# Roots of K and of the first query pair on ScalarE, the first pair turned into two PSUM banks, and the next two pairs prepared behind its first exponentials

## What was changed

- In layers 1 and 2 the inverse square roots of K's sums and of pair 0's sums are taken together on ScalarE, as exp(-0.5 ln s + ln LIFT), over one tile `lead`, and then refined by one Newton step of three small VectorE instructions. K's high halves are written by one ScalarE copy.
- Pair 0's turned second head goes to another PSUM bank; ScalarE copies the first head, VectorE the second, and `qB` of pair 0 is copied in two halves; scores of the second head wait for the second half.
- The sums, high halves, turn and copies of pair 1, and the copy and sum of pair 2, stand later in each engine's order, behind the first exponentials and masks of pair 0.
- The split of V into halves moves from the end of the lead-in to behind the first masked scores of pair 0, in all three layers.
- In layers 1 and 2 K and V are projected ahead of pair 0's queries; in layer 2 the blend of the core's own rows starts one copy earlier. ScalarE's function tables are loaded by hand at four places.

The diff, cut to its core:

```diff
+
+LIFT = 2.0 ** 15
 N_BIAS = 4
 N_WLOAD, N_W16 = 5, 6
...
+
+        lead = sb("lead", [P, 6, 3 * T])
...
+        second_head_turned = psT[0][:].bitcast(F16)
 
...
-                    elif it.n == 0:
-
-                        rsqrt(rsq("k", layer), kss[:, 0], kss[:, 1], kss[:, 2], 1.0, 1e-24)
 
                 def q_rsqrt_norm(it):
 
-                    if not it or not norm:
+                    if not it or not norm or it.n == 0:
                         return
...
-                        if n == 0:
-                            keys_values(n, t - 1)
+                        keys_values(n, t - 1)
                         if n < 2:
-
                             first_query_rows(n, t - 1)
-                        if n:
-                            keys_values(n, t - 1)
 
...
-                            ins = pe.transpose(psX16[:, (tiles * h + t) * P:(tiles * h + t + 1) * P],
-                                               qs[:, t, h, :, :].rearrange("p c d -> p (c d)"), ident16[:])
+                            o = second_head_turned[:, t * P:(t + 1) * P] if it.n == 0 and h else \
+                                psX16[:, (tiles * h + t) * P:(tiles * h + t + 1) * P]
+                            ins = pe.transpose(o, qs[:, t, h, :, :].rearrange("p c d -> p (c d)"), ident16[:])
...
-                            pe.wait_ge(qB_first, layer + 1)
+                            pe.wait_ge(qB_first, 2 * layer + 1)
                         else:
 
                             seen = it.n // 2 + (PAIRS // 2 - 1) * layer if it.n % 2 == 0 else it.n // 2 + 1 + PAIRS // 2 * layer
                             pe.wait_ge(qB_copied[it.n % 2], 16 * seen)
+                    if h == 1 and t == 0 and it.n == 0:
+                        pe.wait_ge(qB_first, 2 * layer + 2)
                     await_(pe, masked, number - 2)
...
-                    q_turn(after)
+                    if not second_pair(after):
+                        q_turn(after)
                     av(before, 0)
                     out_sums(before, 1, 6)
                     turn(before, 1, 2)
@@ -1075,6 +1085,8 @@
                     score(it, 1, 2)
                     turn(it, 0, 0)
                     score(it, 1, 3)
+                    if second_pair(after):
+                        q_turn(after)
                     out_sums(it, 0, 2)
                     null_scores(after)
...
 
...
+
+                def lead_roots(it):
+
+                    n = T + 2 * tiles
+                    act.wait_ge(k_bounded, layer)
+                    act.wait_ge(q_summed, it.count(1, 1, 1))
+                    nc.scalar.activation(lead[:, 1, 0:n], lead[:, 3, 0:n], ACT.Ln).then_inc(q_rsqrt, 1)
+                    act.wait_ge(q_rsqrt, it.count(2, 1, 1))
+                    nc.scalar.activation(lead[:, 2, 0:n], lead[:, 1, 0:n], ACT.Exp, bias=lift_bias[:],
+                                         scale=-0.5).then_inc(q_rsqrt, 1)
+
+                def high_keys():
+                    act.wait_ge(kn2_ready, layer)
+                    nc.scalar.copy(ks[:], kn2[:].unsqueeze(2).to_broadcast([P, T, 2, DH])).then_inc(ks_high, 1)
 
...
+                        lead_roots(Item(layer, 0))
+                        high_keys()
                         pair_squares(Item(layer, 1))
                     else:
...
+                    if it.n == 0:
+                        nc.scalar.copy(qT[0][:, 0, 0:tiles * P].rearrange("p (t n) -> p t n", n=P),
+                                       turned(layer, psX16[:, 0:tiles * P])).then_inc(qT_copied, 1)
+                        return
                     nc.scalar.copy(qT[it.n % 2][:, :, 0:tiles * P].rearrange("p h (t n) -> p h t n", n=P),
...
+                def second_pair(it):
+                    return it is not None and it.n == 1
+
                 def body(before2, before, it, after, after2):
-                    q_copy(after2)
+                    if not second_pair(after):
+                        q_copy(after2)
                     prT_copy(before, 1, 0)
                     null_weight(before)
                     exp(it, 0, 0)
                     prT_copy(before, 1, 1)
                     exp(it, 0, 1)
                     exp(it, 0, 2)
-                    qT_copy(after)
+                    if not second_pair(after):
+                        qT_copy(after)
                     prT_copy(before, 1, 2)
                     exp(it, 0, 3)
+                    if second_pair(after):
+                        q_copy(after2)
                     prT_copy(it, 0, 0)
                     exp(it, 1, 0)
                     exp(it, 1, 1)
+                    if second_pair(after):
+                        qT_copy(after)
...
-                vec.tensor_reduce(kss[:, 0], ksq[:], AX_X, ALU.add).then_inc(rsq_in, 1)
-                step(vec.tensor_tensor(kn[:], kv_rows(0), kscale[:, layer, :].unsqueeze(1).to_broadcast([P, T, DH]), ALU.mult))
+                link(vec.tensor_reduce(lead[:, 0, 0:T], ksq[:], AX_X, ALU.add))
+                vec.tensor_scalar(lead[:, 3, 0:T], lead[:, 0, 0:T], LIFT ** 2, 1e-24 * LIFT ** 2, ALU.mult, ALU.max
+                                  ).then_inc(k_bounded, 1)
+
+            def lead_sums(it):
+
+                n = T + 2 * TILES[it.layer]
+                dve.wait_ge(q_squared, it.count(1, 1, 1))
+                link(vec.tensor_reduce(lead[:, 0, T:n].rearrange("p (t h) -> p t h", h=2), qsq[:, 0:TILES[it.layer]], AX_X, ALU.add))
+                vec.tensor_scalar(lead[:, 3, T:n], lead[:, 0, T:n], (LIFT / NORM_SCALE) ** 2,
+                                  1e-24 * (LIFT / NORM_SCALE) ** 2, ALU.mult, ALU.max).then_inc(q_summed, 1)
+
+            def refine_roots(it):
+
+                n = T + 2 * TILES[it.layer]
+                dve.wait_ge(q_rsqrt, it.count(2, 2, 1))
+                bounded, square, root, refined = (lead[:, which, 0:n] for which in (3, 4, 2, 5))
+                link(vec.tensor_tensor(square, root, root, ALU.mult))
+                link(vec.scalar_tensor_tensor(square, square, -0.5 / LIFT ** 2, bounded, ALU.mult, ALU.mult))
+                link(vec.scalar_tensor_tensor(refined, square, 1.5, root, ALU.add, ALU.mult))
 
             def kv_rows(which):
                 return psO[:].rearrange("p (t c d) -> p t c d", t=T, c=2)[:, :, which, :]
 
-            def values(layer):
-
-                link(vec.tensor_tensor(vd[:], kv_rows(1), nv[:].unsqueeze(1).to_broadcast([P, T, DH]), ALU.subtract))
+            def values_less_null(layer):
+                step(vec.tensor_tensor(vd[:], kv_rows(1), nv[:].unsqueeze(1).to_broadcast([P, T, DH]), ALU.subtract))
+
+            def value_halves():
+                join()
                 link(vec.tensor_scalar(vh[:], vd[:], VALUE_SCALE, None, ALU.mult))
                 vec.scalar_tensor_tensor(vl[:], vd[:], VALUE_SCALE, vh[:], ALU.mult, ALU.subtract).then_inc(v_halved, 1)
 
-            def keys(layer):
-
+            def mask_column(layer):
                 step(vec.tensor_copy(kls[:, :, 1, 0:1], maskv[:, 0 if layer == 0 else 1, :].unsqueeze(2)))
-                if LAYERS[layer]["norm"]:
-                    dve.wait_ge(rsq_out, rsq("k", layer) + 1)
-                    scaled, scales = kn[:], kss[:, 2].unsqueeze(2)
-                else:
-                    scaled, scales = kv_rows(0), kscale[:, layer, :].unsqueeze(1)
-                join()
-                link(vec.tensor_tensor(kn2[:], scaled, scales.to_broadcast([P, T, DH]), ALU.mult))
+
+            def raw_keys():
+                mask_column(0)
+                link(vec.tensor_tensor(kn2[:], kv_rows(0), kscale[:, 0, :].unsqueeze(1).to_broadcast([P, T, DH]), ALU.mult))
...
             def own_keys():
 
                 dve.wait_ge(flag_loaded, 16)
                 for u in range(T // 2):
-                    dve.wait_ge(xn_copied, 2 * T + 2 * u + 2)
+                    dve.wait_ge(xn_copied, 2 * T + 2 * u + 1)
                     own, pair = slice(u * P, (u + 1) * P), xT[:, :, 2 * u * P:2 * (u + 1) * P].rearrange("p c (f n) -> p f c n", f=2)
                     vec.tensor_scalar(blend[:, :, own], pair[:, 0], flag[:, 1:2], None, ALU.mult).then_inc(own_blend, 1)
                     dve.wait_ge(own_blend, u + 1)
+                    dve.wait_ge(xn_copied, 2 * T + 2 * u + 2)
                     vec.scalar_tensor_tensor(xT_own[:, :, own], pair[:, 1], flag[:, 0:1], blend[:, :, own], ALU.mult, ALU.add
...
-            def keys_values(layer, pair_sum, first_queries):
+            def keys_values(layer, pair_sum, first_scaled, first_high, first_low):
 
                 dve.wait_ge(kv_done, layer + 1)
-                if LAYERS[layer]["norm"]:
-                    keys_norm(layer)
-                    pair_sum(Item(layer, 0))
-                keys(layer)
-                if layer:
+                if not LAYERS[layer]["norm"]:
+                    raw_keys()
+                    first_high(Item(layer, 0))
+                    first_low(Item(layer, 0))
+                    return
```

(107 more changed lines are left out.)

9 lines of the change are left out of this document (4 added, 5 removed).

## What the kernel has to compute

```python
# L0: mixture of 8 experts (top 2) and 2 shared ones on x (4 x 512 x 256); x = x + L0(x)
# L1: multi-query attention, 16 heads of 64, one K/V head, a given bias, a null key and value
...
# L2 and L3: the same attention with normalized Q and K and a bias from a small network
    def ln(x, g, eps=1e-05): ...
    def l2norm(t):
        n = jnp.maximum(jnp.linalg.norm(t, axis=-1, keepdims=True), 1e-12)
        return t / n
    xn = ln(x, g_norm)
    q = (xn @ Wq).reshape(b, n, HEADS, DIM_HEAD).transpose(0, 2, 1, 3)
    kv = xn @ Wkv
    k, v = (kv[..., :DIM_HEAD], kv[..., DIM_HEAD:])
    nk = jnp.broadcast_to(null_kv[0], (b, 1, DIM_HEAD))
    nv = jnp.broadcast_to(null_kv[1], (b, 1, DIM_HEAD))
    k = jnp.concatenate([nk, k], axis=1)     # v likewise (without norm)
    v = jnp.concatenate([nv, v], axis=1)
    q = l2norm(q) * q_scale
    k = l2norm(k) * k_scale
    sim = jnp.einsum('bhid,bjd->bhij', q, k) * SCALE
    sim = sim + attn_bias                    # null bias, then rel_pos_bias
    sim = jnp.where(causal, neg, sim)        # and the padding mask m
    attn = jax.nn.softmax(sim, axis=-1)
    out = jnp.einsum('bhij,bjd->bhid', attn, v)
    out = out.transpose(0, 2, 1, 3).reshape(b, n, HEADS * DIM_HEAD)
    return ln(out @ Wout, g_out)
...
    x = x + L0(x); x = x + L1(x); x = x + L2(x); x = x + L3(x)
```

## Baseline

| | |
|---|---|
| Time, median of 3 runs | 377.4 us (375.16 to 386.42) |
| The profiled execution | 374.36 us; span 372.6 us on its slowest core (362.1 to 372.6) |
| Busy share of the span | PE 85%, VectorE 81%, weight load 69%, ScalarE 65%, GpSimd 39% |
| Chain that ended last, by engine | PE 31%, DVE 28%, ACT 16%, issue 10%, POOL 6%, DMA 6% |

### Profiler output for the unedited kernel

How to read it: one execution, slowest core, us unless ns; L and a number is a source line. 1 busy time by engine, 2 the same in 40 slices (tenths; PEclk the granted TensorE clock), 3 DMA queues, 4 the chain that set the end, 5 groups by cost and what they waited for, 6 DMA issues and landing times.

```text
span 372.6 us, 9306 instructions; the slowest of 8 cores (362.1 to 372.6 us)
## 1 busy us (share of the span) xinstructions
PE 317.4 (85%) x3310; PEld 255.6 (69%) x3310; DVE 300.5 (81%) x933; ACT 242.1 (65%) x636; POOL 146.9 (39%) x208
## 2 busy tenths in 40 slices
PE   2479979697879999978978799999888977999893
PEld 1156646343858999968867489999767864888682
DVE  0286999978689999997385889999984677999964
ACT  3246554334379999997214699999985034799950
POOL 3182449146653222100165645555200347465201
PEclk9857999899999999999999699999999987899999
DMA  4749991000704544473000032532621000000000
GB/s 127 220 109 299 329 328 58 0 5 3 258 14 157 172 162 157 127 234 106 4 0 0 6 81 75 168 105 73 182 76 58 0 2 1 17 16 7 19 2 28
DMA packets 18846, 35.24 MB, mean 95 GB/s; under 512 B 3920, under 2 KB 10576, under 8 KB 17776
## 3 DMA queue, kind: packets, MB, share of 16 engines
q1 hardware_dynamic: 18224, 29.39, 26.6%
q10 hardware_dynamic: 576, 5.24, 3.9%
HBM read 31.99 MB, written 0.34 MB: 87 GB/s over the span
## 4 chain that ended last, share of the span: by engine, by line
PE 31%; DVE 28%; ACT 16%; issue 10%; POOL 6%; DMA 6%; SPq 1%; DVEq 0%; POOLq 0%; ACTq 0%
ACT over L1273 7%; PE bank L812 6%; PE bank L978 5%; ACT over L1283 4%; DVE over L1766 4%; DMA over<-in_experts_dram 3%; DVE over L1776 3%; PE bank L966 3%; PE bank L967 3%; DMA qB<-qT 3%; PE bank L839 2%; PE bank L733 2%; DVE x L1511 2%; DVE over L1403 2%; POOL rstd L543 1%
## 5 line engine op out<-in xcount | busy, mean ns | idle before, releaser
L1273 ACT ACTIVATE over<-over,nmax 128x512 f32<-128x512 f32 (+3 forms) x160 | 91.3, 574 | 4.1 <-DVE nmax L1766 4.1
L1766 DVE CUSTOM_DVE_ANT_0 over<-bank,bias_space,sn 128x512 f32<-128x512 f32 (+3 forms) x160 | 86.4, 555 | 5.6 <-PE bank L967 4.5
L1776 DVE SCALAR_TENSOR_TENSOR over<-bank,over 128x512 f16<-128x512 f32 (+1 forms) x128 | 73.6, 582 | 11.0 <-ACT over L1283 10.6
L1283 ACT ACTIVATE over<-bank 128x512 f16<-128x512 f32 (+1 forms) x128 | 65.6, 519 | 13.4 <-PE bank L978 12.5
L978 PE MATMUL bank<-ident,over 128*128 128x128 f32 x416 | 66.8, 279 | 7.0 <-DVE over L1776 5.6
L978 PEld LDWEIGHTS bank<-ident,over 128*128 128x128 f32 x416 | 48.0, 143 | 16.8 <-ACT over L1273 8.5
L966 PE MATMUL bank<-kh,qT 128*128 128x512 f16 (+3 forms) x160 | 49.3, 318 | 4.2 <-DMA qB<-qT 2.0
L967 PE MATMUL bank<-kl,qB 65*128 65x512 f16 (+3 forms) x160 | 49.6, 318 | 0.0
L647 POOL TENSOR_TENSOR qs<-qn,qs 128x512 f16<-128x512 f32 (+1 forms) x21 | 20.9, 996 | 56.8 <-DVE qs L1708 56.8
L997 PE MATMUL bank<-vh,over 128*128 128x64 f16 x416 | 41.4, 193 | 0.5 <-DVE over L1776 0.5
L999 PE MATMUL bank<-vh,over 128*128 128x64 f16 x416 | 41.4, 193 | 0.0
(11 more groups left out here) (175 smaller groups left out, 734.8 us busy)
## 6 DMA issues: line engine op xcount, KB each, us to landing
bias_space<-bias_rows SPq DMA_DIRECT2D x16, 512.0 KB, 4.5
bias_space<-in_bias_dram SPq DMA_DIRECT2D x4, 1280.0 KB, 14.5
bias_space<-in_bias_dram ACTq DMA_DIRECT2D x4, 1280.0 KB, 6.6
over<-in_experts_dram SPq DMA_DIRECT2D x10, 384.0 KB, 7.1
over<-in_L_cond_Wq_dram SPq DMA_DIRECT2D x2, 1024.0 KB, 7.7
over<-in_L_cond_Wout_dram SPq DMA_DIRECT2D x2, 1024.0 KB, 8.3
qB<-qT SPq DMA_DIRECT2D x14, 128.0 KB, 2.8
wq<-in_L_cond_Wq_dram SPq DMA_DIRECT2D x1, 1024.0 KB, 9.5
```

The lines of the kernel that those rows point to most:

```text
L1273: nc.scalar.activation(w, w, ACT.Exp, bias=nmax[it.n % 2][:, t, h:h + 1], scale=-1.0, accum_out=rsum[it.n % 2][:, t, h:h + 1]).then_inc(ex ...
L1283: nc.scalar.activation(prh[h][:, at:at + n], psT[number % 2][:, 0:n], ACT.Copy, scale=PROB_SCALE).then_inc(prT_high, 1)
L1766: vec.tensor_tensor_reduce(pr[h][:, offs[t]:offs[t] + n], psS[number % 3][:, 0:n], bt, negd, sn[it.n % 2][:, t, h:h + 1], ALU.add, ALU.min ...
L1776: vec.scalar_tensor_tensor(prl[h][:, at:at + n], psT[number % 2][:, 0:n], PROB_SCALE, prh[h][:, at:at + n], ALU.mult, ALU.subtract).then_i ...
```

## Forecast, written ahead of the run

The change was taken to act on some 30 us, lead-ins and first pairs, leaving steady pairs with VectorE nearly full. Layer gains and losses summed to roughly 0.5 to 1 us off 377.4, so 376.6 us, range 371.5 to 380.5.

## Timing with the edit

Slower: a run takes 0.86% more time than it did.

| | before | changed |
|---|---|---|
| Time, median of 20 runs | 377.71 us (374.35 to 391.96) | 382.13 us (376.81 to 395.98) |
| Ratio of the times | | 1.0086, 95% interval 1.0050 to 1.0123 |
| The profiled execution | 374.36 us, span 372.6 | 378.46 us, span 376.7 (364.8 to 376.7 by core) |

The medians also hold runs in which the cores of a die show a lower granted clock; the ratio leaves them out. By the ratio the changed kernel is about 3.2 us slower: less than 2%, but more than the error of the measurement, where a forecast of 376.6 us had it a shade faster.

The account below looks back on a forecast made before the run.

Parts of the forecast that it names:

- Pair 1's head start: Layer 1, pair 1: its 5.6 us head start goes, first score up to 1.5 us later; layer 1 between -1 and +1 us.
- The date of the copy: Layer 1, pair 1's queries: copied behind pair 0's exponentials at about 215.3, where it was 211.89.
- The DMA into `qB`: Layer 1, pair 1: stands behind the query copy, so the first score comes no earlier, up to 1.5 us later.
- The clock: TensorE, pair 0: shorter idle keeps it at 1.00, about 2 us less in layer 1; about 369 us, over 2% faster, chance 0.05.
- The lead-in of layer 1: First score about 1.4 us earlier: ScalarE roots about 0.5, split copy and V's halves out of the way 0.9.
- V's halves among the masks: VectorE, pair 0's masked scores: about 1.5 to 1.9 us added, barely fitting 1.9 us spare in 9.10 us.
- Layer 2: Layer 2: half the rows, shorter powers, K's keys ready later as they wait for pair 0's sums; about zero.
- Layer 0: Layer 0's lead-in: loses only V's halves, about 1 us gained, partly returned.

## Review

### Why the prediction was wrong

The forecast was 376.6 us, a shade faster; measured was a ratio of 1.0086 (1.0050 to 1.0123), about 3.2 us slower. The main cause: preparing pair 1 behind pair 0's first masks and exponentials takes away the head start that hid a long chain through four engines. The kernel before with this reordering alone was slower by a ratio of 1.0146 (1.0102 to 1.0191), and its stretch between the first masks of pairs 0 and 1 of layer 1 grew from 9.06 to 13.38 us; in the whole change it grew to 13.12 us. The rest of the change does not pay by itself either: with the reordering alone undone the kernel was slower than before by a ratio of 1.0117 (1.0047 to 1.0187).

A "first mask" below is the first masked score of a pair on VectorE; the lead-in of layers 1 and 2 is counted from the end of ScalarE's squares of K to pair 0's first mask. Stretches are medians of the 8 cores.

- **Pair 1's head start** is the step that failed. The forecast saw that pair 1 would be copied later and put its first score "no earlier than before, up to 1.5 us later", so layer 1 at plus or minus 1 us. Measured, from K squared to pair 1's first mask layer 1 took 20.9 us instead of 18.6: 2.3 us lost; on the traced cores the first score came 3.1 us later, counted from K squared (18.0 us before, 217.49 and 199.50; 21.1 after, 219.49 and 198.37). The date of the copy was forecast 0.9 us too late: 215.3 on the old trace is 15.8 us behind K squared, and on the traced core the copy began 14.9 us behind it (213.29), near the end of a chain of 7.9 us from pair 1's sum (206.44) to the copy's end (214.30). What was left out is what TensorE's fixed order puts behind that copy: the null products, two groups of turned probabilities and pair 3's 16 query products, all ahead of pair 1's first score. The forecast compared the copy with the score directly and counted the 5.6 us between them as slack. In the old trace TensorE came to the null products, the first work that needs the copy, 1.3 us behind the copy's end; only these 1.3 us were slack. The DMA into `qB`, which the forecast named behind the copy, was not what came last: it landed 10.4 us behind pair 0's first mask, and the query products ended at 12.7 us or later.
- **The clock** was named only as a way to a faster kernel: shorter idle stretches might keep it high. It went the other way. Around layer 1's pair 0 TensorE's clock was granted at 0.50 (1.2 GHz) for 6.8 us on every core before, for 10.2 us on six cores and 13.7 on two after the change. Pair 3's 16 query products, which end pair 0's stretch, took 1.95 us on every core before and 2.75 to 3.59 after. Of the 4.06 us by which the stretch grew, these products are therefore about 0.9 (medians 1.95 and 2.86); the other 3.15 passed before they began (6.82 and 9.97 us behind the first mask), and that is nearly all the chain: on cores where the clock came back early, in the run described next, they still began 9.63 to 9.75 us behind it. That TensorE's idle time keeps the clock low is shown in part. In the stretch of the changed kernel TensorE now waits in pieces (busy 11.65 of 13.8 us on the slowest core); before, it was busy without a gap from 209 to 213 us, ahead of the rise at 213.9. Filling that idle time with transposes that nobody reads, the order unchanged, ended the low clock after 6.8 us or less on four of eight cores, where the products took 1.95 us and the stretch about 11.9 instead of 13.1; on the other four nothing was gained. The kernel's ratio was then 1.0031 (0.9988 to 1.0074), which overlaps with the changed kernel's.
- The Trainium skill, "TensorE: Matmul & The Clock Gate", section "What's actually happening", says that a gate halves the array's clock by how busy the array has recently been. These runs agree in direction, with 6.8 us of low clock before and 10.2 and more behind more idle pieces, and with four of the eight filled cores.
- **The lead-in of layer 1** was forecast about 1.4 us shorter, 0.5 by the roots on ScalarE and 0.9 by the split copy and V's halves out of the way. It was 1.75 us shorter (9.54 to 7.79 us), but that the number came close is partly luck. The reordering alone gave 0.43 of it (9.54 to 9.11), for which the forecast had no term; V's halves gave 0.59 (with them put back the lead-in was 8.38); about 0.7 is left for the roots and the split copy, if the parts simply add. And with pair 1's old order kept, nothing of the gain was left (9.60).
- **V's halves among the masks** were forecast at 1.5 to 1.9 us that just fit into VectorE's spare time. Two of their three instructions moved there in layer 1 and took 0.29 and 0.42 us: the low halves' 1.19 us in the old trace had held a wait for GpSimd. VectorE was busy only 8.63 of 13.8 us. With V's halves put back in the lead-in pair 0's stretch was 13.98 us: they were not the trouble.
- **Layer 2** was forecast at about zero. It lost 1.1 us (13.50 to 14.62 us from K squared to pair 1's first mask): the roots gave nothing with half the rows (lead-in 7.42 to 7.58), and pair 0's stretch grew by 1.02 us; with the reordering alone it grew by 1.33.
- **Layer 0** was forecast to gain about 1 us, partly returned. Its lead-in, from the last copy of the turned stream to the first mask, gained 0.34 us. From that copy to the layer's last mask the median was 75.7 us before and 75.4 changed, while the cores of one trace differ by 1.9 us and more, so no more than that shows.

The parts nearly close the sum: -0.34 and -0.44 ahead of layer 1, +2.31 in it, +1.12 in layer 2 make 2.65 of some 3.2 us.

Why the reordering undone did not bring the time back: pair 0's stretch fell from 13.12 to 10.59 us, but the lead-in rose from 7.79 to 9.60. VectorE's old order takes pair 1's high halves ahead of the first mask, and pair 1's power on GpSimd now starts 0.9 us later, behind pair 0's roots and K's high halves on ScalarE; VectorE stood idle 0.94 us for it in layer 1 and 1.62 us in layer 2, where the two stretches then took 15.7 us in sum instead of 13.5. With the high halves of layer 1 moved behind the second mask the lead-in took 8.3 us and the stretch about 11.8, so layer 1 took 20.2 us in both forms, 18.6 before. So the roots on ScalarE serve pair 0 at the expense of pair 1, which is the one that sets the end. About 0.8 of these 1.6 us are pair 3's query products at the low clock (2.8 us in both forms, 1.95 before). The other 0.8 or so passed before they began; how much of that is TensorE's earlier work at the low clock stays open.

### To carry to other kernels

When work is moved from a lead-in to behind a pipeline's first stage, follow the moved item to the first result that needs it through every engine's fixed order, with the work that stands ahead of that result in the queue, and not only to its own copy: of 5.6 us between the start of a copy and its score only 1.3 were slack here, the rest was the copy itself and other work. A shorter lead-in is worth something only if the second item is ready too; count to the second item's first result. A wait can cost twice: here the chain cost about 3 us, and the TensorE work behind it another 0.9 at the lower clock.

### What was not expected of the hardware

- The same program had the low clock for different lengths on different cores: in the changed kernel 10.2 us on six and 13.7 on two, in the filled one 3.4 to 10.2. On the slowest core of the changed kernel TensorE's waits in a stretch of 13.8 us were 0.7, 0.2 and 1.1 us long, and the clock stood at 0.50 for 13.2 us of it. Why the same filling ended the low clock early on four cores and not on the other four is not known.
- The low halves of V (`vl`, 128x256 in layer 1) took 1.19 us on every core of the kernel before, where they start just behind GpSimd's scaling of 128x512 and end 0.28 us behind its end (206.76 to 207.80; 206.89 to 208.08). They took 0.42 us in the changed kernel beside GpSimd's power of 128x8, 0.43 with the reordering alone, where GpSimd was idle, and 1.14 with the reordering undone, beside GpSimd's squares of 128x512. Not every VectorE instruction is held up so: a masked score of 128x256 took 0.48 us beside GpSimd's low halves of 128x512 and 0.47 elsewhere.
- For the roots of K and of pair 0, two ScalarE instructions of 128x12 (0.21 and 0.30 us) and three refining ones on VectorE (0.17 us each) replaced GpSimd powers of 1.04 us (128x4) and 1.67 us (128x8).
